# The recurrent layers of a decoder kernel by thirds of the channels, with the squares of contexts moved

## What was changed

Each half's gates, products, scan and projection are cut into three thirds of the channels, with a semaphore count for each. One operation on VectorE, max(hid + b + 0.5, sigmoid), which reads hid from PSUM, stands in for ScalarE's relu and VectorE's min and add. Each sequence has 57 columns in place of 56, with a pad column ahead of its steps (factor 0, value 1), written once, so the two small operations before each scan go. The squares, the adds and the second norm go by halves of the channels. The second third's projection of half 1 is put ahead of half 0's sums. On ScalarE the squares of contexts stand ahead of the norms of the layer, and VectorE's sums of contexts stand before the stage and after the first layer.

```diff
+        SEQ = Q + 1
+        NP = B // 2 * SEQ
+        FG, ZG = [[t[:, :, :].rearrange("p m n -> p (m n)")[:, 0:3 * NP].rearrange("p (m n) -> p m n", m=3) for t in ts] for ts in ((PM, PN), (PO, PQ))]
+        ST = [turned[:, 3 * NP * s:3 * NP * (s + 1)].rearrange("p (m n) -> p m n", m=3) for s in range(2)]
+        def steps_of(t, k):
+            return t[:, k, :].rearrange("p (b q) -> p b q", q=SEQ)[:, :, 1:SEQ]
...
 (TensorE)
             def sums(s, n):
-                pe.wait_ge(on("rms_squared%d" % s), n + 1)
                 for k in range(2):
+                    pe.wait_ge(on("rms_squared%d" % s), 2 * n + k + 1)
...
-            def gru(s, i):
-                pe.wait_ge(on("scan_ready%d" % s), i + 1)
-                for m in range(2):
-                    for k in range(3):
-                        last = mm(bank(3 * s, NH, NH * m), wo[:, i, k, 128 * m:128 * m + 128], ST[s][:, k, :], start=(k == 0), stop=(k == 2))
-                last.then_inc(on("gru_made%d" % s), 1)
-            tiles = list(enumerate((3, 4, 5, 0, 1, 2)))
+            def gru(s, i, k):
+                pe.wait_ge(on("scan_ready%d" % s), 3 * i + k + 1)
+                for m, j in (((0, 0),), ((0, 1), (1, 0), (1, 1)), ((0, 2), (1, 2)))[k]:
+                    last = mm(bank(3 * s + m, NH), wo[:, i, j, 128 * m:128 * m + 128], steps_of(ST[s], j), start=(j == 0), stop=(j == 2))
+                if k == 2:
+                    last.then_inc(on("gru_made%d" % s), 1)
+            tiles = list(enumerate((3, 0, 4, 1, 5, 2)))
...
-                gru(0, i)
+                for k in range(3):
+                    gru(0, i, k)
+                for k in range(2):
+                    gru(1, i, k)
                 sums(0, 2 * i + 1)
-                gru(1, i)
+                gru(1, i, 2)
 (ScalarE)
             def gates(s, i):
-                for n, m in enumerate((3, 4, 5, 0, 1, 2)):
...
+                for k in range(3):
+                    act.wait_ge(on("hg_made%d" % s), 3 * i + k + 1)
+                    gate, hidden = [bank(3 * s + k, NH, NH * n).rearrange("p (b q) -> p b q", q=Q) for n in range(2)]
+                    fn(steps_of(FG[s], k), gate, ACT.Sigmoid, scale=-1.0, bias=r_nbhg[:, i, k:k + 1])
+                    fn(steps_of(ZG[s], k), gate, ACT.Sigmoid, bias=vec("L1_attn_bhg", 6 * i + 3 + k))
+                    fn(steps_of(ST[s], k), hidden, ACT.Sigmoid, bias=vec("L1_attn_bhg", 6 * i + k)).then_inc(on("gates_ready%d" % s), 1)
...
                 act.preload_act_table_set(EXP_LN_SET)
-                squares(0, 2 * i + 1)
-                (... and the other seven squares and inverses of the layer)
                 if i in (0, 2):
                     mean(i // 2)
                     squares3(i // 2, 0)
                     squares3(i // 2, 3)
...
+                squares(0, 2 * i + 1)
+                (... and the other seven, in the order of before)
 (VectorE)
+            c_sum(0, 0)
             dve.wait_ge(on("h_made"), 1)
...
-                link(stt(g, g, 0.5, RL[s], ALU.min, ALU.add))
-                link(tt(z, z, g, ALU.mult))
-            def scan(s):
-                ...
+            def tile(s, i, k):
+                dve.wait_ge(on("gates_ready%d" % s), 3 * i + k + 1)
+                z, g = steps_of(ZG[s], k), steps_of(ST[s], k)
+                link(stt(g, bank(3 * s + k, NH, NH).rearrange("p (b q) -> p b q", q=Q), r_half[:, i, k:k + 1], g, ALU.add, ALU.max))
                 link(tt(z, z, g, ALU.mult))
+                dve.tensor_tensor_scan(ST[s][:, k, :], FG[s][:, k, :], ZG[s][:, k, :], 0.0, ALU.mult, ALU.add).then_inc(on("scan_ready%d" % s), 1)
...
             for i in range(L):
-                values(0, i)
-                scan(0)
-                values(1, i)
+                for k in range(3):
+                    tile(0, i, k)
+                for k in range(2):
+                    tile(1, i, k)
                 add_gru(0, i)
-                scan(1)
+                tile(1, i, 2)
                 floor(0, 2 * i + 1)
                 add_norm(0, i)
                 add_gru(1, i)
...
-                if i in (0, 2):
-                    c_sum(i // 2, i // 2)
+                if i == 0:
+                    c_sum(1, 1)
```

More of the change, by code:

```diff
@@ L307, in decoder_kernel @@
         half_of = [slice(NH * s, NH * s + NH) for s in range(2)]
-        FG, ZG, ST, RL = [[t[:, :, :].rearrange("p m n -> p (m n)")[:, 3 * NH * s:3 * NH * (s + 1)].rearrange("p (m n) -> p m n", m=3)
-                           for s in range(2)] for t in (PM, PN, PO, PQ)]
+        SEQ = Q + 1
[4 more added lines that the diff above has]
+            return t[:, k, :].rearrange("p (b q) -> p b q", q=SEQ)[:, :, 1:SEQ]
         wp = sb("wp", [128, HID])
@@ L312, in decoder_kernel @@
         r_nbhg = sb("r_nbhg", [128, L, 3])
+        r_half = sb("r_half", [128, L, 3])
         def room(t, at, shape):
@@ L1459, in squares @@
             def squares(s, n):
-                act.wait_ge(on("rms_in%d" % s), n + 1)
-                fn(SQ[:, :, half_of[s]], HH[:, :, half_of[s]], ACT.Square).then_inc(on("rms_squared%d" % s), 1)
+                for k in range(2):
+                    act.wait_ge(on("rms_in%d" % s), 2 * n + k + 1)
+                    fn(SQ[:, k, half_of[s]], HH[:, k, half_of[s]], ACT.Square).then_inc(on("rms_squared%d" % s), 1)
             def inverse(s, n):
@@ L1508, in _ @@
                     root(0)
+                squares(0, 2 * i + 1)
+                inverse(0, 2 * i + 1)
+                squares(0, 2 * i + 2)
+                squares(1, 2 * i + 1)
+                inverse(0, 2 * i + 2)
+                inverse(1, 2 * i + 1)
+                squares(1, 2 * i + 2)
+                inverse(1, 2 * i + 2)
             c_high(0, 0, 0)
@@ L1909, in _ @@
             gates = vec("L1_attn_bhg", 0, 6 * L).rearrange("p (l t) -> p l t", l=L)[:, :, 3:6]
+            hidden = vec("L1_attn_bhg", 0, 6 * L).rearrange("p (l t) -> p l t", l=L)[:, :, 0:3]
+            ts(r_half[:, :, :], hidden, 0.5, None, ALU.add)
             link(ts(r_nbhg[:, :, :], gates, -1.0, None, ALU.mult))
             norm(3, Y[:, :]).then_inc(on("y_ready"), 1)
+            for value, t in ((0.0, FG), (1.0, ZG)):
+                for s in range(2):
+                    pads = t[s].rearrange("p m (b q) -> p (m b) q", q=SEQ)[:, :, 0:1]
+                    ts(pads, ones[:, 0:3 * B // 2].unsqueeze(2), value, None, ALU.mult)
+            c_sum(0, 0)
             dve.wait_ge(on("h_made"), 1)
@@ L1914, in _ @@
                 for m in range(2):
-                    last = ts(HH[:, m, half_of[s]], bank(2 + m, NH, NH * s), vec("L1_attn_bp", m), None, ALU.add)
-                last.then_inc(on("rms_in%d" % s), 1)
+                    ts(HH[:, m, half_of[s]], bank(2 + m, NH, NH * s), vec("L1_attn_bp", m), None, ALU.add).then_inc(on("rms_in%d" % s), 1)
             def floor(s, n):
@@ L1920, in floor, with scaled @@
                 ts(T1[:, half_of[s]], bank(6 + s, NH), 1e-24, None, ALU.max).then_inc(on("rms_max%d" % s), 1)
[L1922 to L1932, removed]
-                link(stt(g, g, 0.5, RL[s], ALU.min, ALU.add))
-                link(tt(z, z, g, ALU.mult))
-            def scan(s):
[L1938 to L1944, removed]
+            def scaled(s, n, gain, k0, k):
+                return stt(HN[:, k, half_of[s]], HH[:, k, half_of[s]], vec(gain, k0 + k), RS[:, half_of[s]], ALU.mult, ALU.mult)
+            def tile(s, i, k):
+                dve.wait_ge(on("gates_ready%d" % s), 3 * i + k + 1)
+                z, g = steps_of(ZG[s], k), steps_of(ST[s], k)
+                link(stt(g, bank(3 * s + k, NH, NH).rearrange("p (b q) -> p b q", q=Q), r_half[:, i, k:k + 1], g, ALU.add, ALU.max))
+                link(tt(z, z, g, ALU.mult))
+                dve.tensor_tensor_scan(ST[s][:, k, :], FG[s][:, k, :], ZG[s][:, k, :], 0.0, ALU.mult, ALU.add).then_inc(on("scan_ready%d" % s), 1)
             def add_gru(s, i):
@@ L1948, in add_gru @@
                 for m in range(2):
-                    last = stt(HH[:, m, half_of[s]], bank(3 * s, NH, NH * m), vec("L1_attn_bo", 2 * i + m), HH[:, m, half_of[s]], ALU.add, ALU.add)
-                last.then_inc(on("rms_in%d" % s), 1)
+                    stt(HH[:, m, half_of[s]], bank(3 * s + m, NH), vec("L1_attn_bo", 2 * i + m), HH[:, m, half_of[s]], ALU.add, ALU.add).then_inc(on("rms_in%d" % s), 1)
             def add_norm(s, i):
-                link(scaled(s, 2 * i + 1, "L1_attn_g2", 2 * i))
-                tt(HH[:, :, half_of[s]], HH[:, :, half_of[s]], HN[:, :, half_of[s]], ALU.add).then_inc(on("rms_in%d" % s), 1)
+                dve.wait_ge(on("rms_inverse%d" % s), 2 * i + 2)
+                dve.wait_ge(on("rms_in%d" % s), 4 * i + 4)
+                for k in range(2):
+                    link(scaled(s, 2 * i + 1, "L1_attn_g2", 2 * i, k))
+                    tt(HH[:, k, half_of[s]], HH[:, k, half_of[s]], HN[:, k, half_of[s]], ALU.add).then_inc(on("rms_in%d" % s), 1)
             def next_norm(s, i):
```

(6 more changed lines are left out.)

## What the kernel has to compute

```python
x = x + _L0_attn_ref(_layernorm(x, axis=-1), ...)
x = x + _L0_xattn_ref(...)
x = x + _L0_ffn_ref(...)
x = x + _L1_attn_ref(_layernorm(x, axis=-1), ...)   # the recurrent sublayer
x = x + _L1_xattn_ref(_layernorm(x, axis=-1), ctx_768, ...)
x = x + _L1_ffn_ref(...)

# in _L1_attn_ref: HID = 256, L = 4, DI = 384
h = x @ Wp + bp
for i in range(L):
    xn = rmsnorm(h, g1[i], HID)
    hg = xn @ Whg[i] + bhg[i]
    hid, gate = (hg[..., :DI], hg[..., DI:])
    log_coeffs = -jax.nn.softplus(gate)                      # log of the factor f = sigmoid(-gate)
    log_values = -jax.nn.softplus(-gate) + log_g(hid)        # log of z * g(hid), z = sigmoid(gate)
    out_scan = heinsen_scan_log(jnp.pad(log_coeffs, pad), jnp.pad(log_values, pad))
    gru = out_scan[:, 1:, :] @ Wo[i] + bo[i]                 # state 1 first, then s = f * s + z * g
    h = gru + h
    h = rmsnorm(h, g2[i], HID) + h
h = rmsnorm(h, gf, HID)
...
```

## The kernel as it stood

| | |
|---|---|
| time, median of 3 | 953.09 us (952.83 to 953.21) |
| the profiled execution, its span | 955.49 us, 953.8 us |
| granted clock of TensorE, mean of the span | 0.895 |
| the same in 428 to 458, 458 to 466, 466 to 500, 500 to 535 | 0.94, 1.00, 0.85, 0.85 |
| busy in 466 to 500 (34 us): TensorE, VectorE, ScalarE | 21.81, 14.65, 20.82 us |
| last inverse root of a layer's two halves ends at | 461.5, 495.7, 527.4, 562.4 us |
| the two contexts' loads stand in the DMA row until about | 422 us |

### Its profile

The page is one execution under the profiler, slowest core; times in us unless marked ns, Lnnn a source line. Parts: engine busy times, 40 slices in busy tenths (PEclk is TensorE's granted clock), DMA queues, the critical chain, the costliest instruction groups (busy, mean ns, idle before and its releaser), DMA issues.

```text
span 953.8 us, 10206 instructions
## 1 busy us (share of the span) xinstructions
PE 801.0 (84%) x3568; PEld 577.2 (61%) x3568; DVE 611.3 (64%) x846; ACT 543.8 (57%) x1010; POOL 246.2 (26%) x150
## 2 busy tenths in 40 slices
PE   5567999999999997557586568899999999999952
PEld 3345556556655565327574545588888888888731
DVE  2846889889999852745445466477677676661037
ACT  1343666666665631226745652779889789777402
POOL 4250000000000020000000010267676677678500
PEclk9676999999999996679987777799999999999975
DMA  5526435455533015010000000001011010000000
GB/s 135 119 54 140 95 93 129 114 114 115 135 84 88 21 53 199 0 49 1 0 1 0 0 15 12 3 25 37 10 45 27 19 45 18 4 20 22 1 0 10
DMA packets 48201, 48.95 MB, mean 51 GB/s; under 512 B 32110, under 2 KB 41782, under 8 KB 48149
## 3 DMA queue, kind: packets, MB, share of 16 engines
q1 hardware_dynamic: 42885, 45.71, 19.4%
q10 hardware_dynamic: 5265, 2.60, 1.1%
HBM read 28.67 MB, written 0.50 MB: 31 GB/s over the span
## 4 chain that ended last, share of the span: by engine, by line
PE 66%; DVE 19%; ACT 8%; DMA 4%; issue 2%; POOL 1%; ACTq 0%; POOLq 0%; SPq 0%; DVEq 0%
PE ps L892 12%; PE ps L739 11%; PE ps L829 5%; PE ps L876 4%; PE ps L877 4%; PE ps L878 4%; PE ps L631 4%; PE ps L703 4%; DMA scratch<-SH 3%; PE ps L725 3%; PE ps L914 3%; PE ps L1107 3%; DVE MX L1693 2%; DVE prob_room L1735 1%; DVE MXC L1666 1%
## 5 line engine op out<-in xcount | busy, mean ns | idle before, releaser
L621 POOL TENSOR_TENSOR PL<-P,PH 125x896 fp32r<-125x896 f32 x96 | 208.6, 2174 | 121.1 <-ACT PH L1371 121.1
L739 PE MATMUL ps<-prob_room,CX 125*97 125x448 f32 (+1 forms) x384 | 177.0, 543 | 0.0
L1245 ACT ACTIVATE prob_room<-ps,col_top 125x448 f32<-125x448 f32 x192 | 119.9, 633 | 47.8 <-PE ps L725 47.5
L1735 DVE SCALAR_TENSOR_TENSOR prob_room<-prob_room 125x448 f32<-125x448 f32 x192 | 112.3, 618 | 23.6 <-ACT prob_room L1245 16.1
L1666 DVE TENSOR_REDUCE MXC<-ps 128x2 f32<-128x1000 f32 (+1 forms) x77 | 88.3, 1147 | 56.8 <-PE ps L829 56.8
L1368 ACT ACTIVATE P<-ps,col_top 125x896 f32<-125x896 f32 x96 | 97.0, 1010 | 45.4 <-PE ps L878 44.7
L1693 DVE TENSOR_REDUCE MX<-ps 112x1 f32<-112x1500 f32 x64 | 109.3, 1712 | 15.4 <-PE ps L703 14.8
L725 PE MATMUL ps<-QS,KS 98*125 98x224 f32 x384 | 117.3, 388 | 0.7 <-DMA QS<-scratch 0.6
L725 PEld LDWEIGHTS ps<-QS,KS 98*125 98x125 f32 x384 | 71.4, 191 | 57.8 <-issue 47.1
L1371 ACT ACTIVATE PH<-ps,col_top 125x896 fp32r<-125x896 f32 x96 | 96.1, 1001 | 0.0
L703 PE MATMUL ps<-KS,QS 96*112 96x500 f32 x192 | 71.3, 482 | 6.0 <-DVE MX L1693 6.0
(11 more groups left out here) (366 smaller groups left out, 1477.1 us busy)
## 6 DMA issues: line engine op xcount, KB each, us to landing
KS<-KH SPq DMA_DIRECT2D x64, 187.5 KB, 3.8
RB<-scratch SPq DMA_DIRECT2D x14, 448.0 KB, 3.7
KS<-KL SPq DMA_DIRECT2D x32, 187.5 KB, 3.9
raw<-in_ctx_dram SPq DMA_DIRECT2D x8, 562.5 KB
CX<-in_ctx_dram SPq DMA_DIRECT2D x7, 562.5 KB
prob_room<-scratch SPq DMA_DIRECT2D x16, 224.0 KB, 3.1
wide_room<-in_L_attn_Whg_dram SPq DMA_DIRECT2D x4, 768.0 KB, 7.6
prob_room<-in_L_attn_Wo_dram SPq DMA_DIRECT2D x4, 384.0 KB, 8.1
```

The lines of the kernel that those rows point to most:

```text
L621: pool.tensor_tensor(PL[g % 3][:, :, :], P1[g % 2][:, :, :], PH[g % 3][:, :, :].bitcast(F32), ALU.subtract).then_inc(on("p_split"), 1)
L739: mm(bank(6 + half, n)[0:CA, :], CX0[b % 4][:, kt, :], P[:, i % PB, 0:n], start=(kt == 0), stop=(kt == KT - 1)).then_inc(on("p_used"), 1)
L1245: fn(P[:, i % PB, 0:HALF], bank(3 + i % SB, HALF)[0:KP, :], ACT.Exp, bias=col_top[0:KP, 0:1]).then_inc(on("p_made"), 1)
L1735: stt(P[:, i % PB, 0:HALF], P[:, i % PB, 0:HALF], TOP_EXP, LB[half][0:KP, :], ALU.min, ALU.max).then_inc(on("p_clipped"), 1)
```

## A guess before measuring

It took the recurrent stage as a chain of short steps with no engine full. Three layers give 10 + 9 + 15 = 34 us, the first 1.5, queueing returns about 5: 30 off 953.1, so 923 us, range 914 to 936.

## On the chip

Faster: a run takes 3.1% less time than it did.

The changed kernel takes 922.75 us (median of 4, 921.06 to 927.87) beside 953.02 us for the kernel before (952.83 to 953.21): a ratio of 0.9693 with a 95% interval of 0.9659 to 0.9728, some 30 us less. The profiled execution took 924.08 us with a span of 922.4 us.

What follows compares the result with a forecast made beforehand.

Steps and rivals of the forecast that it cites:

- The squares of contexts off the path: Second to fourth layers, between last inverse root and gates: 4.7, 2.7 and 5.9 us leave, 13 us together, about 10 staying.
- The first projection 3 us a layer earlier: Second to fourth layers: TensorE takes the first projection when its gate matmuls end, near 468 not 475.4; 9 us in all.
- The projections at full pace: Second to fourth layers: projections without idle time before them run at the first layer's 2.55 us; 5 us a layer, 15 together.
- The first layer 1.5 us shorter: First recurrent layer: a gain of 1.5 us, added to the 34 us of the other three layers.
- Half 1 queueing behind half 0: Recurrent layers, on VectorE: half 1 queues behind half 0 and gives back about 5 us of the gain.
- The way to a slower end: TensorE's sparse sums leave 192 gate matmul records at half pace: 38 us more, ending near 960 us; slower given 0.03.

## Afterwards

### Why the prediction came out right, and where its sum was wrong

The forecast was 923 us and the measured time is 922.75 us. The mechanism was right in part, but several terms of the sum behind it were wrong and made up for each other, so the close fit is luck.

The main cause is ScalarE: the order of its program and the number of its functions. Before, the squares of contexts stood between a layer's last inverse root and the next layer's gates, twice with a wait for VectorE's sum: 13.3 us in the second to fourth layers. After, ScalarE runs without a gap from that root to the layer's first squares (in the second layer 463.05 to 474.99 us), so what is taken out of its program there shortens the layer as long as ScalarE still ends last. The margin is small: in the three layers the first squares start 1.1, 0.8 and 0.5 us behind the end of half 0's adds.

One way through the runs adds up. The three layers take 100.9 us before. With the squares and sums of contexts moved alone they take 82.9 us, 18.0 less: the 13.3 us, and 4.7 us by which the projections' records are shorter. With the whole change except that ScalarE still makes the relu they take 80.5 us (2.4 less), and with the whole change 71.3 us (9.1 less, of which the functions themselves are 6.1). By the whole times, each beside its own kernel before, the three steps are 16.8, 4.6 and 8.9 us. Each sum of layers is one profiled execution, and the four executions with only the squares moved lie 5.8 us apart, so the middle step is not clear of that spread. In another order the parts weigh otherwise: the change without the moved squares brings 16.0 us in the three layers, and moving them then 13.6. No run takes the relu off ScalarE without the thirds, so what that alone would bring is not shown.

- **The squares of contexts off the path, 13 us, of which about 10 stay.** Right in mechanism: 13.3 us left the path. Moved alone they brought 16.8 us in the whole time, as the projections became faster too; on top of the rest they bring about 8.7 us (21.6 us less than before without moving them, 30.3 with it). The forecast had them and the table load hold up the first norm by about 1 us a layer, and that came out: after the change the add of half 0 ends at 473.5 in the second layer and the first squares start at 474.6. What it missed is the first layer, where the moved squares now come ahead of the norms too and cost 2.0 us.
- **The first projection 3 us a layer earlier, as soon as TensorE's gate matmuls end.** The size and the reason are there: it began 14.0 us behind the end of the root in the second layer and now begins 6.0 us behind it, and 4.7 of these 8.0 us are the squares. It begins at 469.09 us without idle time behind the gate matmuls; the scan of the first third had ended at 467.06. What is not there is the price: after the change neither the gate matmuls nor the projections are on that layer's chain in that stretch. With VectorE made to wait for all nine sigmoids of a half, two layers became only 1.0 and 0.4 us longer.
- **The projections at full pace, 5 us a layer.** This is the step that failed. From the start of the first to the end of the second they take 7.7 us in place of 11.8, so they did shrink by 4 us. But that is no gain to add to the others. With the squares moved alone the projections' records became 4.7 us shorter in the three layers together, which is what these gained beyond the 13.3 us. With the squares moved and TensorE kept busy as well, the first projection took 2.54 us in every layer, and the layers went from 27.71, 27.22 and 27.97 us to 27.66, 27.31 and 26.10 only: in two of them ScalarE's twenty-four functions then ended last, and the second projection behind them was slow again. Without the thirds, then, a faster pace went with some 6.5 us of the 15.
- **The lighter ScalarE, not in the sum.** The sum has a time for VectorE's products, but no price for the six functions a layer that leave ScalarE. With the relus put back the kernel took 932.2 us, and the three layers 9.1 us more. This term stood in for what the projections' pace didn't bring.
- **The first layer 1.5 us shorter.** Wrong in the profiled run: it is 3.0 us longer. Two things lengthen it. One is the change's own, the 2.0 us of the moved squares: with them put back the first layer took 38.94 us, 0.9 less than before. The other is TensorE's clock: the 48 gate records took 11.26 us in place of 9.35, at a granted clock of 0.82 in 428 to 455 us (0.94 before in 428 to 458). In the six other runs, with the same matmuls there, they took 9.35 us in four and 11.06 and 11.34 us in two, of which one has the thirds and one doesn't, so the change alone doesn't bring this.
- **Half 1 queueing behind half 0, 5 us back.** The queue is there: in the second layer VectorE takes half 1's first third 1.3 us and its last third 2.9 us after their sigmoids have ended. But these waits are not on the chain, and no run took them alone, so the 5 us stay an estimate.
- **The way to a slower end, gate matmuls at half pace.** It was seen only in part: the first eight of the second layer's gate records took 3.17 us, those of the two layers after it 1.78, and the forty behind them 7.73 us, full pace, in all three.
- **The stretches outside the recurrent layers, not in the sum.** The profiled run is 3.4 us shorter behind the stage and 1.45 us ahead of it, which the forecast didn't count on.

The table loads are a fixed part of ScalarE's stretch: 1.28 us each, two a layer, before and after. The Trainium skill, "ScalarE activation tables: per-element evaluation and per-set limits", section "What a function is on this engine", puts two functions in different sets one table load of 1283 ns apart; the trace agrees, with 1283 ns in every load of the stage.

### What to carry to other kernels

Where several engines hand on in turn, work out for each what its whole program between two fixed points lasts, unrelated work and table loads included, since shortening one engine's step helps only until the next one's program ends last. Prices from a chain of waits can't be added up: here two parts worth 18.0 and 16.0 us alone gave 29.55 together, and a projection that was 4 us of the old chain was off the new one. Unrelated work belongs where its engine waits for others, and a small function taken from the engine whose program ends last counts in full until another's ends last, even where it gives another engine more to do. Work that is moved off one path should be priced where it lands: here the first layer paid 2.0 us for it.

### What the runs showed of the hardware

The times of the changed kernel go with TensorE's granted clock: 924.08, 921.41, 921.06 and 927.87 us had mean granted clocks of 0.905, 0.912, 0.912 and 0.900. The kernel before lay within 0.4 us beside them, but from 951.35 to 957.01 us on the chips of the experiments, so whether the change makes the kernel less even is not shown. In the stage, the same twelve records of a projection took 2.54 us or up to 4.85 us, that is full speed (2.4 GHz) or half (1.2 GHz), by what TensorE had done before: 2.54 us at a granted clock of 1.00 behind 1.32 us of idle time and 4.85 us at 0.50 behind 4.51 us, both after the same 4.70 us of added matmuls. The 3.4 us that the profile after is shorter behind the stage go with a granted clock of 0.85 in the first 47 us of the next sublayer's work, against 0.76 before; whether the change brings that about each time stays open.

The Trainium skill, "TensorE: Matmul & The Clock Gate", section "What's actually happening", calls the slow clock the default, which activity releases, and says that how many matmuls are slow varies from run to run of one kernel. The first layer's gates, 9.35 us in some runs and 11.06 to 11.34 us in others with the same matmuls, agree with the latter.
